# 32-row tiles and one compact key tensor for scores and masked maxima

## The diff under test

`kz` is gone. One tensor `kt` holds each group's keys in 128 rows, and `MX` and `ST` take the 32 rows of a head from it, and from `q1` or `q2`, with a tile position. One instruction evicts a `KS` bank: VectorE for the first, ScalarE for the rest; the copies on the SP queue and the clearing of `kz` on GpSimd go. The `PV` blocks of a slot stand behind both `MX` and `ST` units, and the order of the first spreads is another. The hidden activations of the experts have a tensor of their own, `hidden_hi`; their low parts take `kq`, `spread` and `q1`.

```diff
@@ -39,8 +39,7 @@
 STAGES = [(half, g) for half in range(2) for g in range(G)]
 LAST = len(STAGES) - 1
 EARLY = 5
-KZ_SCALAR = [1, 4]
-DIRECT = len(KZ_SCALAR)
+KS_ON_VECTOR = [(0, 0)]
 LEAD = 2
 LAG = 9
 RING = 12
...
@@ -170,7 +161,7 @@
 def tensor_plan():
     plan = [("WARM", WARM), ("YT", 0), ("WARM", FILLER), ("KP", 0), ("QP", 0), ("WARM", FILLER)]
-    plan += spreads(0) + spreads(1)[:1] + mx(0) + mx(1) + spreads(2)[:1] + mx(2) + spreads(1)[1:] + mx(3)
+    plan += spreads(0) + spreads(1) + mx(0) + mx(1) + mx(2) + spreads(2)[:1] + mx(3)
     plan += [("WARM", 4), ("NMT", 0)] + [step for m in range(HG, HG + LEAD) for step in mx(m)]
     for t, h, scores in slots():
         late = t // G
@@ -183,10 +174,10 @@
         if (t, h) == (0, 1):
             plan.append(("YT", 1))
         first = scores[:1] + [("ST", t, h, 0)] if MX_FIRST[late] and t + h > 0 else [("ST", t, h, 0)] + scores[:1]
-        plan += first + parts[:1] + scores[1:]
+        plan += first + scores[1:]
         if late:
             plan.append(("ST", t, h, 1))
-        plan += parts[1:] + placed(TENSOR_AT, (t, h))
+        plan += parts + placed(TENSOR_AT, (t, h))
     plan += [("NT", LAST - 1), ("L1", FILL)] + [("PV", LAST, b) for b in range(4)] + [("L1", n) for n in range(FILL + 1, LAG + 1)]
     for n in range(NCH):
         plan += placed(TENSOR_BY, n)
@@ -199,8 +190,7 @@
 def scalar_plan():
-    plan = [("CONST",), ("YT", 0), ("KP", 0), ("QP", 0), ("KZ", 0, 0), ("QS",) + SPREADS[0]]
-    plan += [("KZ", 0, h) for h in range(1, KZ_SCALAR[0])] + spreads(2)[:1] + spreads(1) + [("Q2", 0)]
+    plan = [("CONST",), ("YT", 0), ("KP", 0), ("QP", 0), ("QS",) + SPREADS[0], ("KS",) + SPREADS[1], ("QS",) + SPREADS[1], ("KS",) + SPREADS[2], ("Q2", 0)]
     for t, h, _ in slots():
         late = t // G
         if (t, h) == (0, 1):
...
@@ -345,7 +334,8 @@
         kq = sb("kq", [P, 4, S], F32R)
         kq_hi, kq_lo = kq[:, 0:2, :], kq[:, 2:4, :]
         v_op = sb("v_op", [P, T, HEADS, R])
-        kz = sb("kz", [P, G, HG, S], F32R)
+        kt = sb("kt", [P, G, S], F32R)
+        hidden_hi = sb("hidden_hi", [P, RING, S], F32R)
         q1 = sb("q1", [P, G, S], F32R)
         q2 = sb("q2", [P, 2, HALF], F32R)
         junk = sb("junk", [P, 2, S])
@@ -381,8 +371,9 @@
-        h_hi, h_lo = ([kz[:, g, h, :] for g in range(n, n + 2) for h in range(HG)] + [more[:, m, :] for m in range(4)]
-                      for n, more in ((0, q1), (2, kq)))
+        spread_rows = spread[:, :, :, :].rearrange("p w h r -> p w (h r)")
+        h_hi = [hidden_hi[:, n, :] for n in range(RING)]
+        h_lo = [kq[:, n, :] for n in range(4)] + [spread_rows[:, n, :] for n in range(4)] + [q1[:, n, :] for n in range(4)]
         masked = o_sb[:, :, :].rearrange("p a s -> p (a s)")
         y_sum = attn[:, :, :, :].rearrange("p t h e -> p (t h e)")
...
@@ -415,10 +405,7 @@
         kq_hi_ready = sem("kq_hi_ready")
         kq_lo_ready = sem("kq_lo_ready")
         v_ready = sem("v_ready")
-        kt_ready = sem("kt_ready")
-        kz_scalar = sem("kz_scalar")
-        kz_vector = sem("kz_vector")
-        kz_copied = [sem(f"kz_copied{n}") for n in range(G)]
+        kt_ready = {engine: sem(f"kt_ready_{engine}") for engine in ("scalar", "vector")}
         q1_ready = sem("q1_ready")
         xn_ready = sem("xn_ready")
         xr_ready = sem("xr_ready")
...
@@ -550,16 +530,6 @@
             sp.dma_start(wg_s[:, :], w_gate).then_inc(consts_loaded, 16)
             for at, n in enumerate(SPLIT_ORDER):
                 e = 2 * (n % (E // 2))
-                for copied, step in COPIES:
-                    if copied == at:
-
-                        group, first, tokens = step
-                        sp.wait_ge(kz_cleared, group + 1)
-                        sp.wait_ge(kt_ready, KT_AT[step] + 1)
-                        for h in range(HG):
-                            rows = slice(R * h, R * h + R)
-                            sp.dma_start(kz[rows, group, h, first:first + tokens].bitcast(F32),
-                                         x2[rows, group % 2, first:first + tokens].bitcast(F32)).then_inc(kz_copied[group], 16)
                 if at >= WRAW:
                     sp.wait_ge(w_lo_ready, 2 * (at - WRAW + 1))
@@ -598,7 +568,6 @@
                     g.affine_select(out=ident[:, :], in_=ident[:, :], compare_op=ALU.not_equal, fill=1.0, base=0,
                                     pattern=[[-1, P]], channel_multiplier=1).then_inc(ident_steps, 1)
                     g.memset(half_neg[:, :], -0.5).then_inc(mask_steps, 1)
-                    g.memset(kz[:, 0, :, :].bitcast(F32), 0.0).then_inc(kz_cleared, 1)
                 elif k == "LN1":
                     half = step[1]
@@ -613,10 +582,7 @@
                     g.affine_select(out=mask[:, S - P:S], in_=mask[:, S - P:S], compare_op=ALU.is_ge, fill=MASKED, base=0,
                                     pattern=[[-1, P]], channel_multiplier=1).then_inc(mask_steps, 1)
                     g.memset(qn[:, :, :, :, :].bitcast(F32), 0.0).then_inc(rest_cleared, 1)
-                    g.memset(kz[:, 1, :, :].bitcast(F32), 0.0).then_inc(kz_cleared, 1)
                 elif k == "REST":
-                    for n in range(2, G):
-                        g.memset(kz[:, n, :, :].bitcast(F32), 0.0).then_inc(kz_cleared, 1)
                     g.memset(v_op[:, :, :, :], 1.0).then_inc(v_cleared, 1)
                 elif k == "XR":
@@ -680,24 +646,12 @@
                     work_full(act, step)
                     a.activation(kq_hi[:, 0 if k == "KP" else 1, half * HALF:half * HALF + HALF], bank_of(step)[:, 0:HALF],
                                  copy).then_inc(kq_hi_ready, 1)
-                elif k == "KZ":
-
-                    n, h = step[1:]
-                    rows = slice(R * h, R * h + R)
-                    if h == 0:
-                        work_full(act, ("KS",) + SPREADS[n])
-                        act.wait_ge(kz_cleared, n + 1)
-                    a.activation(kz[rows, n, h, 0:HALF], bank_of(("KS",) + SPREADS[n])[rows, 0:HALF], ACT.Identity,
-                                 bias=ones_rows[rows, 0:1]).then_inc(kz_scalar, 1)
                 elif k == "KS":
                     n, first, tokens = step[1:]
-                    kt = x2[:, n % 2, first:first + tokens]
                     work_full(act, step)
-                    if first > 0 and n >= 2:
-
-                        act.wait_ge(kz_copied[n - 2], copies(n - 2, 1))
-                    a.activation(kt, bank_of(step)[:, 0:tokens], ACT.Identity, bias=ones_rows[:, 0:1]).then_inc(kt_ready, 1)
+                    a.activation(kt[:, n, first:first + tokens], bank_of(step)[:, 0:tokens], ACT.Identity,
+                                 bias=ones_rows[:, 0:1]).then_inc(kt_ready["scalar"], 1)
                 elif k == "QS":
                     n, first, tokens = step[1:]
                     work_full(act, step)
@@ -804,14 +758,11 @@
                         j = 2 * half + i
                         v.tensor_scalar(yn[:, j, :], xb[:, j, :], mv[:, j, 0:1], rs[:, half, 0, i:i + 1],
                                         ALU.subtract, ALU.mult).then_inc(yn_ready, 1)
-                elif k == "KS" and KZ_SCALAR[step[1]] < HG:
-                    n = step[1]
-                    dve.wait_ge(kz_cleared, n + 1)
+                elif k == "KS":
+                    n, first, tokens = step[1:]
                     work_full(dve, step)
-                    for h in range(KZ_SCALAR[n], HG):
-                        rows = slice(R * h, R * h + R)
-                        v.tensor_scalar(kz[rows, n, h, 0:HALF], bank_of(step)[rows, 0:HALF], ones_rows[rows, 0:1], None,
-                                        ALU.add).then_inc(kz_vector, 1)
+                    v.tensor_scalar(kt[:, n, first:first + tokens], bank_of(step)[:, 0:tokens], ones_rows[:, 0:1], None,
+                                    ALU.add).then_inc(kt_ready["vector"], 1)
                 elif k in ("KP", "QP"):
                     n, half = 0 if k == "KP" else 1, step[1]
                     cols = slice(half * HALF, half * HALF + HALF)
@@ -1019,17 +970,16 @@
                 elif k == "MX":
                     s, h, u = step[1:]
                     half, g = STAGES[s]
+                    rows = slice(R * h, R * h + R)
                     if h == 0 and u == 0:
-                        if half == 1 or g >= DIRECT:
-                            pe.wait_ge(kz_copied[g], copies(g, half))
+                        pe.wait_ge(*kt_done(g, half * HALF))
                         pe.wait_ge(q1_ready, QS_AT[g, half * HALF, HALF] + 1)
-                    if half == 0 and g < DIRECT:
-                        pe.wait_ge(*kz_done(g, h))
                     bank_free(pe, step)
                     for i, at in max_units(half)[u]:
                         w = (i + 1) * P
-                        last = t.matmul(bank_of(step)[:, at:at + w], q1[:, g, i * P:(i + 1) * P], kz[:, g, h, 0:w], start=True, stop=True)
```

(24 more changed lines are left out.)

## What the kernel has to compute

```python
y = layernorm(layernorm(x) , ln_w, ln_b)
q, k, v = y @ wq, y @ wk, y @ wv            # 16 heads x 8
weights = softmax(q @ k.T / sqrt(8) + causal)
x = x + layernorm(x) + (weights @ v) @ wo
z = layernorm(x)
gate = z @ W_gate                            # 8 experts
mask = softmax over the two largest gates of each token
h = relu(z @ W1[e] + b1[e])                  # 128 -> 512
x = x + mean over e of (h @ W2[e] + b2[e]) * mask[e]
```

## Baseline

| | |
|---|---|
| median of 3 runs | 126.93 us |
| the profiled execution: its own time | 125.36 us |
| the profiled execution: its span, slowest core | 123.6 us |
| the eight cores' spans | 120.2 to 123.6 us |
| PE busy | 110.0 us (89%) |
| PE weight loads busy | 91.7 us (74%) |
| VectorE busy | 99.4 us (80%) |
| ScalarE busy | 79.0 us (64%) |
| GpSimd busy | 89.8 us (73%) |
| granted TensorE clock, mean by core | 0.986 to 1.000 |

### Profiler output for the unedited kernel

How to read it: one execution, slowest core, us unless ns; L and a number is a source line. 1 busy time by engine, 2 the same in 40 slices (tenths; PEclk the granted TensorE clock), 3 DMA queues, 4 the chain that set the end, 5 groups by cost and what they waited for, 6 DMA issues and landing times.

```text
span 123.6 us, 2762 instructions; the slowest of 8 cores (120.2 to 123.6 us)
## 1 busy us (share of the span) xinstructions
PE 110.0 (89%) x847; PEld 91.7 (74%) x847; DVE 99.4 (80%) x299; ACT 79.0 (64%) x186; POOL 89.8 (73%) x115
## 2 busy tenths in 40 slices
PE   4879989999999699999799999889798499999971
PEld 4767779886877457756667889689797488988860
DVE  5596979777999487796887768999991699899981
ACT  2215658866967877687575577795799368976200
POOL 7399939788878566648426825979999599999800
PEclk9999999999999999999999999999999999999998
DMA  2530010134643516150150257000019900000002
GB/s 85 134 129 0 11 35 11 48 102 131 200 123 100 156 38 152 27 166 0 23 152 3 34 104 185 22 0 3 11 33 63 229 14 0 0 5 0 0 0 85
DMA packets 10429, 8.07 MB, mean 65 GB/s; under 512 B 1144, under 2 KB 9392, under 8 KB 10416
## 3 DMA queue, kind: packets, MB, share of 16 engines
q1 hardware_dynamic: 9984, 7.71, 25.3%
q10 hardware_dynamic: 432, 0.20, 0.6%
HBM read 6.84 MB, written 0.28 MB: 58 GB/s over the span
## 4 chain that ended last, share of the span: by engine, by line
PE 65%; DVE 10%; DMA 8%; issue 7%; ACT 6%; SPq 2%; POOL 1%; ACTq 0%
PE pv_ps L1074 8%; PE shared L1032 7%; PE st_ps L1057 6%; PE shared L1125 5%; DMA w_raw<-in_w_dram 5%; PE shared L1127 4%; PE shared L1126 4%; PE pv_ps L1143 3%; PE pv_ps L1146 3%; DMA early<-in_x_dram 3%; PE pv_ps L1144 3%; PE st_ps L1146 2%; PE st_ps L1144 2%; PE st_ps L1143 2%; PE shared L971 2%
## 5 line engine op out<-in xcount | busy, mean ns | idle before, releaser
L844 DVE CUSTOM_DVE_ANT_0 junk<-shared,mask 128x128 f32<-128x128 f32 (+1 forms) x64 | 28.8, 488 | 6.9 <-PE shared L1032 5.1
L719 ACT ACTIVATE p<-st_ps 128x384 f32<-128x384 f32 (+1 forms) x48 | 24.4, 528 | 6.7 <-PE st_ps L1057 6.4
L638 POOL TENSOR_SCALAR_AFFINE_SELECT p<-p 128x256 f32<-128x256 f32 x32 | 13.4, 428 | 12.7 <-ACT p L719 12.6
L644 POOL TENSOR_TENSOR w_lo<-w_raw,w_hi 128x512 fp32r<-128x512 f32 x16 | 20.7, 1295 | 1.8 <-ACT w_hi L731 1.4
L1032 PE MATMUL shared<-kz,q 128*128 128x128 f32 (+1 forms) x64 | 20.4, 369 | 0.7 <-DVE qn L844 0.5
L1057 PE MATMUL st_ps<-q,kz 128*128 128x256 f32 x96 | 19.1, 281 | 0.0
L1057 PEld LDWEIGHTS st_ps<-q,kz 128*128 128x128 f32 x96 | 15.7, 189 | 3.2 <-ACT p L719 1.2
L537 POOL TENSOR_TENSOR kz<-p,kz 128x256 fp32r<-128x256 f32 (+1 forms) x15 | 14.7, 995 | 2.8 <-DVE p L936 2.8
L1125 PE MATMUL shared<-x,w_lo 128*128 128x256 f32 (+1 forms) x44 | 14.0, 318 | 2.1 <-DVE p L936 1.5
L1032 PEld LDWEIGHTS shared<-kz,q 128*128 128x128 f32 x64 | 10.6, 189 | 5.2 <-issue 3.9
L757 ACT ACTIVATE kz<-shared,b_t 128x256 fp32r<-128x256 f32 (+1 forms) x17 | 8.6, 503 | 8.8 <-PE shared L1127 8.8
(11 more groups left out here) (143 smaller groups left out, 303.3 us busy)
## 6 DMA issues: line engine op xcount, KB each, us to landing
w_raw<-in_w_dram SPq DMA_DIRECT2D x8, 512.0 KB, 4.5
p<-masks SPq DMA_DIRECT2D x2, 768.0 KB, 9.1
kz<-x SPq DMA_DIRECT2D x24, 32.0 KB, 1.9
junk<-masks SPq DMA_DIRECT2D x2, 256.0 KB, 6.5
early<-in_x_dram SPq DMA_DIRECT2D x2, 128.0 KB, 3.2
out_dram<-xr SPq DMA_DIRECT2D x2, 128.0 KB, 1.9
wqkv_s<-in_wqkv_dram ACTq DMA_DIRECT2D x1, 192.0 KB, 3.1
wo_s<-in_wo_dram SPq DMA_DIRECT2D x1, 64.0 KB, 3.4
```

What stands on the lines that cost most here:

```text
L638: g.affine_select(out=v, in_=v, compare_op=ALU.is_ge, fill=0.0, base=0, pattern=[[0, 2], [1, P]], channel_multiplier=-1).then_inc(p_masked, 1)
L644: g.tensor_tensor(w_lo[:, n, part], w_raw[:, at % WRAW, part], w_hi[:, n, part].bitcast(F32), ALU.subtract).then_inc(w_lo_ready, 1)
L719: a.activation(p[:, s % 2, h, 4 * u:4 * u + w // P, :].rearrange("p b q -> p (b q)"), st_ps[:, n % 2, 0:w], ACT.Exp, scale=scale).then_inc ...
L844: last = v.tensor_tensor_reduce(out=junk[:, n % 2, at:at + w], in0=bank_of(step)[:, at:at + w], in1=mask[:, S - w:S], op0=ALU.add, op1=ALU ...
```

## Expected

The prediction took TensorE's queue to bound the attention stages, with VectorE close behind. Its terms summed as 126.9 - 0.2 - 1.0 - 1.5 = 124.2 us, in a range of 120.5 to 127.8 us.

## Timing with the edit

Slower: a run takes 22.0% more time than it did.

| | before | after |
|---|---|---|
| median | 126.59 us (4 runs) | 154.18 us (4 runs, 153.67 to 154.80) |
| ratio, 95% interval | | 1.220 (1.207 to 1.234) |
| span of the profiled execution, by core | 120.2 to 123.6 us | 137.1 to 153.0 us |
| granted TensorE clock, mean by core | 0.986 to 1.000 | 0.716 to 0.807 |

The ratio compares the runs in the chip's faster state alone, two of the four after and three of the four before. The kernel became 22% slower, far outside the range. Lines of the page after, of the slowest core (7): the busy time of the engines, and the granted clock in 40 slices of the span.

What follows compares the result with a forecast made beforehand.

Steps and rivals of the forecast that it cites:

- the attention stages are bound by TensorE's queue: Attention stages: PE has no idle time from 30 to 40 us, VectorE close behind at 9.57 of 10 us.
- PE's first wait for the block writes: Before PE folds in the first maxima: one VectorE eviction replaces three, so its wait for ScalarE's key writes goes, 0.2 us.
- the wait for a weight load: SP queue: without key copies a weight load starts earlier, and PE's wait on ScalarE for the queries goes, 1.0 us.
- MX and ST side by side: Slots holding both: different heads on different 32-row tiles may overlap, hiding at most 4.7 us; a third taken, 1.5 us.
- The stated way to slower: Attention slots: no overlap, 32 slots pay 0.19 us each, 6.1 us, giving 131.8 us; slower by over 2% had chance 0.16.

## Review

### Why the prediction was wrong

It forecast 124.2 us; the kernel takes 154.2 us. **The main cause is TensorE's clock.** While MX (the scores for the maxima) and ST (the scores) run on 32-row tiles, the granted clock falls to half, and TensorE, which bounds the attention stages, takes that much longer for all its work there. Shown by: the whole change with 128-row matmuls in place of the tiles, a kernel for timing whose scores mix four heads, takes 121.6 us with the clock at 0.99 to 1.00; the kernel before with the 32-row tiles alone takes 161.2 us with the clock at 0.71 to 0.74; and in the kernel before with 64-row tiles one core of an execution took 122.9 us at a mean clock of 0.980, another 153.0 us at 0.727.

One stretch of 138 matmuls, from the first step that folds maxima into the queries to the third transposition of attention outputs, tells the clock from the tiles. The lines that start and end it (start us, us, engine, line, operation, tensors, forms), first with 128 rows (core 6), then with 32-row tiles at the full clock (core 4, which kept it until 32.9 us), then with 32-row tiles at half clock (core 7):

```profile
15.42 0.36 PE L990 MATMUL shared<-q,ident_r 128*128 128x256 f32 x1
32.35 0.38 PE L922 MATMUL shared<-ident,o_sb 128*128 128x128 f32 x2
```

```profile
14.59 0.36 PE L991 MATMUL shared<-q,ident_r 128*128 128x256 f32 x1
32.79 0.63 PE L922 MATMUL shared<-ident,o_sb 128*128 128x128 f32 x2
```

```profile
17.28 0.56 PE L991 MATMUL shared<-q,ident_r 128*128 128x256 f32 x1
47.30 0.69 PE L922 MATMUL shared<-ident,o_sb 128*128 128x128 f32 x2
```

The stretch takes 16.9 us, 18.2 us and 30.0 us. So the tiles themselves cost 1.3 us in it, and the clock 11.8 us.

The Trainium skill ("TensorE: Matmul & The Clock Gate", section "What's actually happening") names two levels of this clock, 1.2 and 2.4 GHz. The trace agrees: the granted clock of the changed kernel is 0.50 or 1.00, and values between are means over a stretch that holds both.

Point by point:

- **That the attention stages are bound by TensorE's queue**: right, and the reason why the clock weighs so much. With the clock at half, PE ran 56 matmuls from 30 to 40 us instead of 84, at 10.00 of 10 us busy both times.
- **That PE's first wait for the block writes goes (0.2 us)**: the wait went, as forecast. It stood behind four writes on ScalarE (13.69 to 15.62 us), of the second group, and not behind the three on VectorE that the step named. On core 4, at the full clock before and after, the matmuls that fold in the first maxima began at 14.59 us instead of 15.71 us, but most of that was there before: the first MX began at 11.03 instead of 12.07 us. Why it did is open; with 128 rows the eight cores have the fold between 14.2 and 15.9 us.
- **That without the key copies the wait for a weight load goes (1.0 us)**: mis-sized, 0.2 us instead of 1.0. In the run with 128 rows, where the clock is as before, the load started at 34.02 us instead of 34.57 us, and PE still waited 0.8 us for ScalarE's queries. Lines of that run's chain of waits (start us, us, what) show why: the load stood behind GpSimd's split of earlier weights, not behind copies.

```profile
32.11 0.53 ACT w_hi L685
...
32.71 1.30 POOL w_lo L610
...
34.02 6.00 DMA w_raw<-in_w_dram
```

- **That MX and ST side by side save a third of 4.7 us (1.5 us)**: the overlap came, the saving did not. (The 26 slots of the sum are 25, one of which holds two MX heads.) Until its clock fell, core 4 of the changed kernel lost most of its earlier start: a query eviction that started at 33.02 us before started at 32.86 us after. A slot without PV shows where it went. Lines of PE's timeline, first of the run with 128 rows (core 6; L1006 is ST, L981 MX, L965 and L968 a spread, which puts a group's keys or queries into their rows), then of the changed kernel at the full clock (core 4, L1007 ST):

```profile
30.78 0.34 PE L1006 MATMUL st_ps<-q,kt 128*128 128x256 f32 x2
30.95 0.63 PE L981 MATMUL shared<-kt,q 128*128 128x384 f32 x2
31.43 0.28 PE L965 MATMUL shared<-kq,spread 128*128 128x256 f32 x1
31.54 0.28 PE L968 MATMUL shared<-kq,spread 128*128 128x256 f32 x1
31.66 0.34 PE L1006 MATMUL st_ps<-q,kt 128*128 128x256 f32 x2
```

```profile
31.15 0.38 PE L1007 MATMUL st_ps<-q,kt 32*128 32x256 f32 x1
31.16 0.43 PE L981 MATMUL shared<-kt,q 32*128 32x384 f32 x1
...
31.75 0.39 PE L965 MATMUL shared<-kq,spread 128*128 128x256 f32 x1
31.98 0.28 PE L968 MATMUL shared<-kq,spread 128*128 128x256 f32 x1
32.18 0.38 PE L1007 MATMUL st_ps<-q,kt 32*128 32x256 f32 x1
```

  Until the spread starts, the tiled slot takes 0.60 us instead of 0.65; then the first full matmul holds the next one up by 0.23 instead of 0.11 us, and the second the next tiled one by 0.20 instead of 0.12. The slot takes 1.03 instead of 0.88 us.
- **The stated way to slower, that nothing overlaps and every slot pays 0.19 us for one more change of tile form (between tiled and full matmuls), 131.8 us**: the price came near, by luck, for it was the difference of two durations and no measured change. Where small 32-row matmuls were put among the full ones of the kernel before, 91 more changes cost 15.8 us (0.17 us each). The Trainium skill ("TensorEngine Tiling (Array Packing)", section "Key Properties") says that a change of tiling mode drains the engine. The run is in line with that, at those 0.17 us. But it is the smaller loss: at the full clock changes and overlap together came to 1.3 us in the stretch above, with 28 changes instead of 8, and the 131.8 us are 22 us short of the time.

**The step that failed** is one that the prediction took without saying so: its terms are durations read at a granted clock of 1.00, and it held them valid for matmuls of another kind. The runs showed a clock of 0.50 through the attention stages in its place, and the 16.9 us of the stretch above became 30.0 us. No term and no rival had the clock in it, though the stretches that it read had a column for it.

What else the runs settle: the changes of form do not lower the clock for good by themselves, for with 133 of them, more than the 81 of the changed kernel, seven cores held it through the attention stages and one was at half only from 73.0 to 76.4 us; nor does the overlap, for the clock fell to 0.72 to 0.74 with MX alone on tiles and nothing beside it. At the full clock the tiles did not pay where it could be seen, up to 33 us: the stretch above took 18.2 us with 32-row tiles, 16.9 us with 128 rows and 17.1 us in the kernel before.

What stays open: by which rule the chip decides. One more 128-row matmul ahead of each tiled MX did not bring the clock back (203.7 us, 0.66 to 0.68), but it also raised the changes of form from 81 to 186. So much work on few rows is what goes with every lasting fall in the attention stages, and not the whole rule. How the tiles would do at the full clock in the later stages was not measured with 32 rows; with 64 rows, the core that kept 0.980 took 122.9 us in all, beside 120.2 to 123.6 us before.

### What to carry to other kernels

Before moving TensorE's work to small row tiles, ask what it will do to the granted clock: a zero-padded full-height matmul takes as many columns, and here kept the clock at 1.00. Read the clock column first when a PE-bound kernel changes its time; PE's busy share stays at 10 of 10 whether the clock is full or half. And take the parts of a change apart: compact keys, single evictions, the missing copies and clears and the new order together saved 5.1 us with 128-row matmuls, hidden under a loss of 32.6 us. That kernel was for timing only, as its scores mix four heads; how to keep the saving with right scores and the full clock is not shown here.

### What was not expected of the hardware

- The clock fell while PE showed no idle time: core 4 of the changed kernel was busy 3.00 of 3 us from 30 to 33 us, and then at 0.50. What it had run before were 32-row tiles among full matmuls and PV's column tiles.
- Cores of one execution fall at different times: cores 3 and 4 near 33 us (137.5 and 137.1 us), core 7 for good near 15 us (153.0 us). From then on the clock of the changed kernel came back only when the 128-row expert matmuls had begun (97.1 us on core 7, the last ST at 93.0 us).
- Two row tiles start within 0.01 us of each other, and a change between a tiled and a full matmul costs about 0.1 us on each side at the full clock (0.23 for 0.11, 0.20 for 0.12).
